# Group-norm squares moved to GpSimd, ScalarE's middle images written out, chunk steps shifted, in a two-layer attention kernel

### What does this kernel compute?

```python
# layer 0: single head over 256 channels
S = softmax(einsum('bcn,bcm->bnm', Wb @ x, Wc @ x), axis=-1)
y = gamma * einsum('bcm,bnm->bcn', Wd @ x, S) + x

# layer 1: group norm, then 4 heads of 64 channels
xr = y.reshape(b, 32, 8, h, w)
mean = xr.mean(axis=(2, 3, 4)); var = xr.var(axis=(2, 3, 4))
hn = (xr - mean) * rsqrt(var + 1e-5) * gn_gamma + gn_beta
q, k, v = wq @ hn + bq, wk @ hn + bk, wv @ hn + bv
attn = softmax(einsum('bhdq,bhdk->bhqk', q, k) * 64 ** -0.5, axis=-1)
out = y + (wp @ einsum('bhqk,bhdk->bhdq', attn, v) + bp)
```

### What was edited?

The squares of the deviations move from VectorE to GpSimd, with a semaphore of their own: for the first set ahead of the first tile of layer 0's last image, for the second behind the tile that GpSimd normalises at step 14 of layer 1's first image. ScalarE's loop over images 1 and 2 of layer 1 becomes two copies in a row; the other engines keep theirs. The chunks of the next image are normalised at steps 5, 9, 13 and 17 in place of 7, 10, 14 and 17, and their high and low parts move with them.

```diff
+GN_STEP = 13
-NORM_STEPS1 = [7, 10, 14, 17]
+NORM_STEPS1 = [5, 9, 13, 17]
+        gn_squared = sem("gn_squared")
@@ gpsimd
+            def norm_squares(n):
+
+                images = slice(*GN_SETS[n])
+                pool.wait_ge(gn_dev_ready, n + 1)
+                nc.gpsimd.tensor_tensor(gn_sqdev[:, images, :], gn_dev[:, images, :], gn_dev[:, images, :],
+                                        ALU.mult).then_inc(gn_squared, 1)
...
             for t in range(T0_IMAGE):
+                if t == 0:
+                    norm_squares(0)
                 if t == 2:
                     norm_root(0)
...
                         normalise(T1_BASE + T1_IMAGE * i, s + 1)
+                    if plan.first and s == GN_STEP + SUM_BEHIND:
+                        norm_squares(1)
                     if plan.first and s == 17:
                         norm_root(1)
@@ scalar
             image1(0)
-            with act.Fori(1, IMAGES - 1) as i:
+            for i in range(1, IMAGES - 1):
                 image1(i)
             image1(IMAGES - 1)
@@ vector
-                link([nc.vector.tensor_tensor(gn_dev[:, images, :], gn_mv[:, images, :, 0], gn_mean[:, images, :],
-                                              ALU.subtract)])
-                nc.vector.tensor_tensor(gn_sqdev[:, images, :], gn_dev[:, images, :], gn_dev[:, images, :],
-                                        ALU.mult).then_inc(gn_dev_ready, 1)
+                nc.vector.tensor_tensor(gn_dev[:, images, :], gn_mv[:, images, :, 0], gn_mean[:, images, :],
+                                        ALU.subtract).then_inc(gn_dev_ready, 1)
@@ tensor
-                        pe.wait_ge(gn_dev_ready, 1)
+                        pe.wait_ge(gn_squared, 1)
                         norm_group(plan, "gn1", 0, gn_sqdev, 1)
...
-                        pe.wait_ge(gn_dev_ready, 2)
+                        pe.wait_ge(gn_squared, 2)
                         norm_group(plan, name, 1, gn_sqdev, 1)
```

### What does the profiler show before the change?

The page is one execution under the profiler, slowest core; times in us unless marked ns, Lnnn a source line. Parts: engine busy times, 40 slices in busy tenths (PEclk is TensorE's granted clock), DMA queues, the critical chain, the costliest instruction groups (busy, mean ns, idle before and its releaser), DMA issues.

```text
span 712.5 us, 11954 instructions
## 1 busy us (share of the span) xinstructions
PE 699.5 (98%) x3924; PEld 594.3 (83%) x3924; DVE 537.1 (75%) x878; ACT 455.2 (64%) x820; POOL 229.9 (32%) x214
## 2 busy tenths in 40 slices
PE   7999999999999999999999999999999999999997
PEld 6888888888888887877888887887987888888886
DVE  4665365456547728899888889888889988889996
ACT  4552254145226516789777779777779877778874
POOL 0120021012013303366332356423346523334431
PEclk9999999999999999999999999999999999999999
DMA  8000310040030175500257300165401145501001
GB/s 275 6 2 30 96 51 15 29 132 0 32 128 17 46 177 128 153 1 1 75 133 172 95 31 30 48 160 133 134 15 44 30 122 127 136 16 45 1 31 59
DMA packets 29100, 52.72 MB, mean 74 GB/s; under 512 B 3456, under 2 KB 5760, under 8 KB 29056
## 3 DMA queue, kind: packets, MB, share of 16 engines
q1 hardware_dynamic: 29056, 52.19, 26.6%
HBM read 18.62 MB, written 8.39 MB: 38 GB/s over the span
## 4 chain that ended last, share of the span: by engine, by line
PE 89%; DVE 4%; ACT 3%; issue 2%; DMA 1%; SPq 0%; ACTq 0%; DVEq 0%
PE acc L1096 45%; PE scores L1096 26%; PE trans L1130 18%; DVE negmax L778 1%; DMA w_later<-in_wlater 1%; ACT prob L585 1%; DVE pt_lo L796 1%; ACT pt_hi L595 1%; DVE o_sum L999 0%; ACT h_hi L643 0%; DVE gn_sqdev L832 0%; SPq L385 0%; ACT o_sum L699 0%; SPq L380 0%; DVE rsum L783 0%
## 5 line engine op out<-in xcount | busy, mean ns | idle before, releaser
L505 POOL TENSOR_SCALAR prob<-prob,rsum 128x1024 f32<-128x1024 f32 x159 | 179.7, 1130 | 467.6 <-DVE rsum L783 467.6
L595 ACT ACTIVATE pt_hi<-trans 128x512 fp32r<-128x512 f32 x320 | 175.0, 595 | 129.6 <-PE trans L1130 127.0
L778 DVE TENSOR_REDUCE negmax<-scores 128x1 f32<-128x1024 f32 x160 | 194.2, 1214 | 45.5 <-PE scores L1096 44.1
L796 DVE TENSOR_TENSOR pt_lo<-trans,pt_hi 128x512 fp32r<-128x512 f32 x320 | 204.5, 680 | 10.1 <-ACT pt_hi L595 9.7
L585 ACT ACTIVATE prob<-scores,negmax 128x1024 f32<-128x1024 f32 x160 | 179.2, 1120 | 30.2 <-DVE negmax L778 28.7
L1130 PEld LDWEIGHTS trans<-ident,prob 128*128 128x128 f32 x1280 | 146.9, 140 | 31.5 <-DVE pt_lo L796 5.3
L1130 PE MATMUL trans<-ident,prob 128*128 128x128 f32 x1280 | 168.8, 274 | 3.3 <-DVE pt_lo L796 2.6
L1096 PE MATMUL scores<-k_st,q_st 128*128 128x512 f32 x512 | 137.7, 391 | 0.0
L1096 PEld LDWEIGHTS scores<-k_st,q_st 128*128 128x128 f32 x512 | 95.9, 188 | 20.8 <-ACT prob L585 0.2
L1096 PE MATMUL acc<-pt_hi,v_st 128*128 128x512 f32 (+1 forms) x264 | 106.8, 407 | 0.6 <-DVE pt_lo L796 0.6
L1096 PE MATMUL acc<-pt_lo,v_st 128*128 128x512 f32 (+1 forms) x264 | 101.0, 385 | 0.0
(11 more groups left out here) (121 smaller groups left out, 890.9 us busy)
## 6 DMA issues: line engine op xcount, KB each, us to landing
k_st<-qk SPq DMA_DIRECT2D x64, 256.0 KB, 4.7
q_st<-qk SPq DMA_DIRECT2D x64, 128.0 KB, 2.4
x_raw<-in_x SPq DMA_DIRECT2D x8, 512.0 KB, 7.0
y_out<-in_x SPq DMA_DIRECT2D x16, 256.0 KB, 3.8
y_scratch<-y_out SPq DMA_DIRECT2D x16, 256.0 KB, 2.0
y_in<-y_scratch SPq DMA_DIRECT2D x4, 1024.0 KB, 7.6
y_res<-y_scratch SPq DMA_DIRECT2D x16, 256.0 KB, 3.6
out<-y_res SPq DMA_DIRECT2D x16, 256.0 KB, 2.1
```

Source lines behind the costliest of these rows:

```text
L505: nc.gpsimd.tensor_scalar(p, p, rsum[:, t % 2:t % 2 + 1], 1.0, ALU.mult, ALU.mult)\
L595: nc.scalar.activation(pt_block(pt_hi, (t // 4) % 2, t, h), trans[:, h, :].rearrange("p (j n) -> p j n", n=P), ACT.Copy).then_inc(pt_high, 1)
L778: nc.vector.tensor_reduce(negmax[:, t % 2:t % 2 + 1], scores[:, t % 2, :], AX_X, ALU.max, negate=True).then_inc(max_ready, 1)
L796: nc.vector.tensor_tensor(pt_block(pt_lo, slot, t, h), trans[:, h, :].rearrange("p (j n) -> p j n", n=P), pt_block(pt_hi, slot, t, h).bitc ...
```

### How fast was the old version?

| | |
|---|---|
| median of 3 runs | 713.91 us (713.75 to 716.0) |
| profiled execution | 714.32 us, its span 712.5 us |
| TensorE matmul busy | 699.5 us (98%) |
| VectorE busy | 537.1 us (75%) |
| ScalarE busy | 455.2 us (64%) |
| GpSimd busy | 229.9 us (32%) |
| chain that ended last | TensorE 89%, VectorE 4%, ScalarE 3%, issue 2%, DMA 1% |
| granted TensorE clock | 0.999 of full speed |
| load of `y_in`, issue to landing | 7.6 us (median of 4) |
| one normalised tile on GpSimd (L505) | mean 1130 ns |
| one normalised chunk on GpSimd (L515) | mean 797 ns |

### What happened to the run time?

Change in run time: -0.49%.

The kernel takes 710.28 us in the median of 7 runs (709.77 to 712.68), against 713.91 us (713.66 to 716.0) of the kernel before: a ratio of 0.9951, with a 95% interval of 0.994 to 0.9963. It is 0.5% faster, 3.6 us, and the forecast of 712.3 us, no lower than 711.3, asked for too little.

A forecast was written before the change was run, and what follows sets the result against it. The prediction took TensorE, busy 98% of the span in layer 1, as the bound and counted only its closable idle time: 713.9 - 1.0 (squares) - 0.8 (loop) + 0.2 (chunks) = 712.3 us, range 711.3 to 713.8.

The forecast's parts named there:

- The squares of the deviations: Layer 1, image 0, step 14: moving the 1.06 us VectorE instruction ends TensorE's 1.02 us wait for pt_lo; gain 1.0 us.
- ScalarE's loop over images 1 and 2: Edge between layer 1's middle images: writing it out removes ScalarE's 2.18 us idle and TensorE's 0.78 us wait; gain 0.8 us.
- the two single stalls that were forecast: In layer 1, TensorE's 1.02 us wait for pt_lo and 0.78 us wait at the middle images' edge; gains 1.0 and 0.8 us.
- The chunks of the next image's input: Layer 1: earlier chunks cost nothing at the load, but meetings at steps 13 and 14 were allowed 0.2 us.
- The danger that was named: Image 0's load lands 3 us later, normalise waits, small stalls at steps 13 and 14 of three images: about 716.2 us.
- The premise under the sum: Layer 1: TensorE, busy 98% of the span, sets the time; only its idle time that the change can close counts.

### Why the forecast of 712.3 us was too high

The kernel went from 713.91 to 710.28 us, a ratio of 0.9951 (0.994 to 0.9963); the forecast was 712.3 us, with a range from 711.3 to 713.8 us. The direction was right, the size was not. **The main cause of what was measured: in the middle of images 1 and 2 of layer 1 the chain through ScalarE and VectorE sets TensorE's pace for some six tiles, and two parts of the change shorten it there, beside the two single stalls that were forecast.** By the leads of the traces (the start of each of VectorE's row maxima, against the kernel before), layer 1's images 1 and 2 gave 1.7 us in that stretch, the loop's edge 1.0 us and image 0 1.5 us (1.09 us from the squares and 0.45 us from the chunks, each measured alone). The three parts run one by one won 1.5 us (chunks), 1.75 us (loop) and 0.75 us (squares) in their traces from the first row maximum to the last, 4.0 us in sum against 3.8 us of the whole change. By the medians of the measured times they won 0.5, 1.65 and 0.6 us, 2.7 us in sum against 3.6 us; single executions of one kernel differ by up to 3.5 us, so the sizes of the parts rest on the traces.

- *The squares of the deviations, moved from VectorE to GpSimd and forecast at 1.0 us: the stall was right, a cost was missing.* The VectorE instruction over 128 x 2 elements took 1.06 us because GpSimd's normalise had begun 0.08 us before it, and with it gone from VectorE the stretch of image 0 got 1.09 us shorter. But both kernels with the squares on GpSimd lose 0.24 us at the end of layer 0, a term that the forecast lacked; with the squares alone 0.75 us are left of the gain. The forecast also had `gn_dev` end before the normalise began, yet it ended at 318.50 and the normalise began at 318.45. In the whole change a part of the stall comes back: the third chunk now runs ahead of GpSimd's `o_lo`, which then lasts until 317.87, and `gn_dev`, a VectorE instruction with two operands in SBUF as well, ended at 317.89 after 0.53 us instead of 0.16. With the chunk moved on GpSimd and nothing else, image 0 lost 0.38 us. The Trainium skill, in "SBUF — State Buffer", section "Who interferes with whom", says that only the port pair of VectorE and GpSimd causes contention, and that it is an exclusive lock. The traces agree, with 319.59 and 319.58 us as the ends of the two instructions before the change, and 317.89 and 317.87 us after it.
- *ScalarE's loop over images 1 and 2, written out and forecast at 0.8 us: right mechanism at the edge, half of the size in all.* The forecast took TensorE's idle piece of 0.78 us at the edge between the middle images for the whole price. The edge alone was worth 1.00 us: the transposes behind the idle piece came 3.64 us after their forerunners and took 1.26 us, and with only the loop written out they came 2.70 us after them and took 1.15 us. And the loop had a second price that no idle piece shows: inside it the exponential began 0.12 us behind the row maximum that released it, written out 0.03 us. One round from maximum to maximum took 2.65 us against 2.56, and that gave 0.37 and 0.38 us more in images 1 and 2. With the loop written out alone the kernel took 712.83 us against 714.48 us, ratio 0.9978 (0.9965 to 0.9991). On the edge, the Trainium skill, in "Runtime: NRT & Kernel Launch", section "Instruction fetch mechanics", says that a taken branch to a place outside the window of fetched pages has to wait for a DMA fetch. The trace agrees as far as it goes: ScalarE stood 2.18 us without a releaser, a queue that carries instructions made a transfer in that time, and with the loop written out both are gone. Whose instructions that transfer brought isn't shown. TensorE kept its own loop, and with ScalarE's written out it had no idle time from 485 to 511 us.
- *The chunks of the next image's input, normalised up to two steps earlier and forecast as a cost of 0.2 us: the step that failed.* The forecast asked which new meetings the moved chunks would make (the load, GpSimd's pair, ScalarE at step 14), and not which old ones they would end. Before, the third chunk's copy on ScalarE (0.62 us) stood at the end of step 15, right ahead of the partial sum of a head's output (0.69 us) and of `pt_hi`, the high part of the transposes, of step 16; two transposes came 3.00 and 2.98 us behind their forerunners. One step earlier it stands by itself, and both distances are 2.71 us in the whole change (2.71 and 2.75 us with the third chunk alone moved). That is 0.5 us in each of images 1 and 2. In image 0 the second chunk's copy stood in the same way, and gave 0.53 us. In its trace the kernel with the chunks alone won 1.5 us, where the forecast had a loss of 0.2. Moving the third chunk alone won the same 0.53 and 0.52 us in images 1 and 2. Leaving ScalarE's copies and GpSimd's low parts at their old steps, with GpSimd's chunks early, lost all of it (714.85 us against 714.48, ratio 1.0002, 0.9988 to 1.0017); leaving only the low parts late lost none of what images 0, 1 and 2 gave. So the place of ScalarE's copy is the cause.
- *The danger that was named, the load of `y_in` in image 0: the time was right, and it was all but harmless.* GpSimd stood 3.91 us for the load, the chunk began at 294.73 (the forecast had 294.7), and TensorE had its tile in time. The tiles around it lost under 0.1 us.
- *The premise under the sum failed.* It counted only idle pieces of TensorE between groups. In this trace a 512-column matmul is recorded at 0.39 us while the next one starts 0.23 us after it, so up to 0.16 us of a wait hides under the record of the one before, and late transposes are drawn longer, 1.25 for 1.03 us. The stretch from 384 to 480 us had 0.17 us of idle time of TensorE in the kernel before, and 0.86 us were won in it.

What stays open is why the moved squares cost 0.24 us at the end of layer 0. GpSimd's normalise of the last tile there began 0.57 us behind the reciprocal that released it, in place of 0.20 us, and TensorE's first projection of layer 1 came 0.2 us later; the timelines show nothing of GpSimd in between.

### What carries over to other kernels?

Where an engine is drawn as busy nearly all the time, measure its pace by the distance between the starts of the same instruction in neighbouring tiles, and compare it over the whole image: the tiles that stand out show what idle pieces hide. Before costing a moved instruction, look at both ends of the move; a copy taken from between two others that already stand ahead of a released engine can be worth most of its length (0.53 us for a copy of 0.62 us). When tiles are paced by a round through two engines, a delay of 0.09 us in each release adds up: here to 0.75 us over two images, beside 1.00 us for the one stall that the profile names.

### What was not expected of the hardware?

- Inside a hardware loop ScalarE's exponential began 0.12 us behind its releaser, outside it 0.03 us, in one and the same trace; the program with the loop written out has 11729 instructions in the trace, with the loop 11954.
- An instruction of VectorE over 128 x 2 elements can take 1.06 or 0.53 us by what GpSimd is doing at that moment, where it takes 0.16 us otherwise; with the long one moved away, the next one in the row was hit.
- Before any changed instruction had run, the traces of single executions differed by up to 2.3 us at the first row maximum (20.16 to 22.46 us), more than any one part of the change is worth; leads taken from there on repeat mostly to 0.02 us, at worst 0.07 us, in the compared stretches that a kernel leaves alone.
